# A two-layer transformer on eight batches: each batch's stages in four strands, modulations in eight small stages

### What is the reference?

```python
c_proj = silu(c) @ W_mod + b_mod                      # layer 0: six rows of D for each batch
shift_a, scale_a, gate_a, shift_m, scale_m, gate_m = split(c_proj, 6)
x = x + gate_a * (attn(modulate(ln(x), shift_a, scale_a)) @ W_proj + b_proj)
x = x + cross(ln(x) @ W_qc + b_qc, ln(context) @ W_kvc + b_kvc) @ W_cproj + b_cproj
x = x + gate_m * (gelu_tanh(modulate(ln(x), shift_m, scale_m) @ W_mlp1 + b_mlp1) @ W_mlp2 + b_mlp2)
# layer 1: every norm has gamma, beta = split(c @ ln_w.T + ln_b); rope on q and k; exact gelu
x = x + attn(rope(q), rope(k), v) @ sa_out_w.T
x = x + cross(rope(q), rope(context @ k_w.T), context @ v_w.T) @ ca_out_w.T
x = x + gelu(adaln(x) @ ffn_w1.T + ffn_b1) @ ffn_w2.T + ffn_b2
```

### What was edited?

A batch's list is split into four strands: the second channel tile of the attention (its `s`, `maxT`, `p`, `pv`, `mix`), the side work (`v`, `cstats`, `context`, `ctx_k`, `ctx_v`, `bias`), the gate rows and modulations, and the rest. Each strand of each slot is a queue of its own, and queue n * 4 + s holds strand n of slot s; queue 12 holds the gate rows and modulations. A new `MERGE` and a new `PLACES` give another order and other banks. The two modulation stages become eight, two for layer 0 and six for layer 1, each with two of the column tiles. Partners are now also kept apart by `mix`, `norm`, `add`, `krope` and `qrope` between them. Waits are added where a stage could count on its own queue's order before: `v` waits for its `ln`, and the first score of either channel tile waits for q and k. Only the first rows of the tables are shown.

```diff
--- before.py
+++ after.py
@@ -31,6 +31,7 @@
 PAIR = 2 * HD
 MAXIMA = 5
 IDLE_PRODUCTS = (8, 3)
+STRANDS = 4
 MODS = 6 * D // P
 NORMS = {(0, 0): (D, 0), (0, 2): (4 * D, 3 * D), (1, 0): (6 * D, 7 * D), (1, 1): (8 * D, 9 * D), (1, 2): (10 * D, 11 * D)}
 PRE = {(0, 0): 0, (0, 1): 1, (0, 2): 2, (1, 2): 3}
@@ -81,71 +82,90 @@
         out += ln(l, 0)
         out += self_in(l)
         if (b, l) == (0, 0):
-            out += [("gate_rows", b), ("mods", b, 0)]
+            out += [("gate_rows", b)] + [("mods", b, 0, i) for i in range(2)]
         out += self_attention(l)
         if (b, l) == (0, 0):
-            out += [("mods", b, 1)]
+            out += [("mods", b, 1, i) for i in range(2 * SITES)]
         out += ln(l, 1) + cross_in(l) + [("ctx_k", b, l), ("ctx_v", b, l)] + cross_attention(l)
         out += ln(l, 2) + [("bias", b, l, 2)] + [("up", b, l, j) for j in range(FT // 2)] + [("down", b, l), ("add", b, l, 2)]
     return out + [("store", b)]
 
 MERGE = (
-    (0, 2), (1, 2), (0, 1), (1, 1), (0, 1), (3, 3), (1, 1), (0, 1), (2, 3), (1, 5), (0, 1), (1, 2), (0, 1), (1, 2), (0, 1), (1, 3),
-    (3, 1), (0, 3), (3, 1), (0, 2), (3, 1), (1, 1), (0, 2), (2, 1), (3, 1), (1, 1), (3, 3), (1, 4), (2, 1), (3, 2), (1, 1), (3, 1),
...
+    (1, 3), (0, 2), (2, 2), (12, 1), (3, 2), (1, 1), (0, 1), (2, 1), (12, 1), (3, 1), (1, 1), (0, 1), (1, 1), (3, 1), (12, 1), (1, 2),
+    (5, 1), (3, 1), (2, 1), (1, 2), (3, 1), (5, 2), (1, 1), (0, 1), (7, 1), (5, 1), (9, 1), (7, 1), (1, 1), (7, 1), (0, 1), (3, 1),
+    (1, 1), (3, 2), (2, 1), (1, 2), (3, 1), (11, 1), (1, 1), (4, 1), (9, 1), (5, 1), (8, 1), (0, 2), (3, 1), (1, 2), (4, 1), (5, 1),
+    (2, 1), (5, 1), (0, 1), (7, 1), (3, 2), (4, 1), (8, 1), (5, 1), (4, 1), (9, 1), (5, 1), (0, 1), (7, 1), (5, 1), (2, 1), (11, 1),
...
 )
 
 
+def strand(st):
+
+    if st[0] in ("s", "maxT", "p", "pv", "mix") and st[4] == 1:
+        return 1
+    if st[0] in ("gate_rows", "mods"):
+        return 3
+    return 2 if st[0] in ("v", "cstats", "context", "ctx_k", "ctx_v", "bias") else 0
+
+
 def plan():
 
-    queues = [[st for b in range(s, B, SLOTS) for st in batch_stages(b)] for s in range(SLOTS)]
+    queues = [[st for b in range(s, B, SLOTS) for st in batch_stages(b) if strand(st) == n] for n in range(STRANDS) for s in range(SLOTS)]
     order = []
     for s, count in MERGE:
         order += queues[s][:count]
@@ -158,13 +178,13 @@
 
 
 PLACES = (
...
 )
 
 
@@ -185,9 +205,15 @@
                 of[first], first = st, None
             else:
                 first = st
-        elif st[0] in ON_TENSOR:
+        elif st[0] in ON_TENSOR or st[0] in ("mix", "norm", "add", "krope", "qrope"):
             first = None
     return of
+
+
+def mod_tiles(l, i):
+
+    at = (3 * D // P if l == 0 else MODS) + i * KT
+    return slice(at, at + KT)
 
 
 class Places:
@@ -539,7 +565,7 @@
                     sp.wait_ge(gates_out, 16)
                     for n in range(SLOTS):
                         load_gates(n)
-                elif st == ("mods", b, 1):
+                elif st == ("mods", b, 1, 2 * SITES - 1):
                     brought(sp, st)
                     load_weights("w_mlp1")
                 elif st == ("ctx_v", b, 0):
@@ -628,7 +654,7 @@
                 if (l, i) not in NORMS:
                     reads(a.activation(xT[s][:], ps, ACT.Copy), key)
                     return
-                act.wait_ge(mod_all_ready, 3 if l else 1 if i == 0 else 2)
+                act.wait_ge(mod_all_ready, 3 + 2 * SITES if l else 1 if i == 0 else 3)
                 scale, shift = (at // P for at in NORMS[(l, i)])
                 for kk in range(KT):
                     last = a.activation(xT[s][:, kk, :], ps[:, kk, :], ACT.Identity, scale=mod_all[:, scale + kk, b:b + 1],
@@ -684,7 +710,7 @@
                 if n:
                     act.wait_ge(probs_used[buf], n)
                 else:
-                    act.wait_ge(mod_all_ready, 2)
+                    act.wait_ge(mod_all_ready, 3)
                     act.wait_ge(gates_out, 16)
                 at = 2 * (u % 2)
                 rows = P if c == SELF else S
@@ -917,13 +943,12 @@
                 brought(dve, key)
                 d.tensor_tensor(gate[:, :, 1], gate[:, :, 0], g_bias[:, 2 * D:4 * D].rearrange("p (n d) -> p n d", n=2), ALU.mult).then_inc(gates_ready, 1)
 
-            def mods(b, l):
-
-                key = ("mods", b, l)
+            def mods(b, l, i):
+
+                key = ("mods", b, l, i)
                 ps = one(full(dve, key))[:, 0:2 * MODS * B].rearrange("p (c b) -> p c b", b=B)
-                c = slice(3 * D // P, 5 * D // P) if l == 0 else slice(MODS, 2 * MODS)
-                n = c.stop - c.start
-                reads(d.tensor_tensor(mod_all[:, c, :], ps[:, c, :], mod_bias[:, c].unsqueeze(2).to_broadcast([P, n, B]), ALU.add), key)
+                c = mod_tiles(l, i)
+                reads(d.tensor_tensor(mod_all[:, c, :], ps[:, c, :], mod_bias[:, c].unsqueeze(2).to_broadcast([P, KT, B]), ALU.add), key)
                 brought(dve, key)
                 d.memset(spare[:], 0.0).then_inc(mod_all_ready, 1)
 
@@ -1034,6 +1059,7 @@
 
             def self_v(b, l):
                 s, key = b % SLOTS, ("v", b, l)
+                brought(pe, ("ln", b, l, 0))
                 ps = one(free(pe, key))
                 for t in range(NT):
                     for kk in range(KT):
@@ -1090,7 +1116,7 @@
             def scores(b, l, c, m, u):
 
                 s, key = b % SLOTS, ("s", b, l, c, m, u)
-                if (m, u) == (0, 0):
+                if u == 0:
                     qk_ready(b, l, c)
                 ps = two(free(pe, key))
                 if c == SELF:
@@ -1200,17 +1226,16 @@
                         last = t_.matmul(ps[:, n * D:(n + 1) * D], silu[:, 3, kk, :], w_mod[:, kk, at:at + D], start=(kk == 0), stop=(kk == KT - 1))
                 fills(last, key)
 
-            def mods(b, l):
-                key = ("mods", b, l)
+            def mods(b, l, i):
+                key = ("mods", b, l, i)
+                if l == 1 and i == 0:
+                    pe.wait_ge(w_ln_load, 16 * SITES)
                 ps = one(free(pe, key))
-                if l == 0:
-                    for c in range(3 * D // P, 5 * D // P):
+                for n, c in enumerate(range(*mod_tiles(l, i).indices(2 * MODS))):
+                    if l == 0:
                         last = mod_cols(ps, w_mod, c, c * P)
-                else:
-                    pe.wait_ge(w_ln_load, 16 * SITES)
-                    for i in range(SITES):
-                        for c in range(2 * D // P):
-                            last = mod_cols(ps, w_ln[i], MODS + i * (2 * D // P) + c, c * P, row=0)
+                    else:
+                        last = mod_cols(ps, w_ln[i // 2], c, (i % 2) * D + n * P, row=0)
                 fills(last, key)
 
             def keep_going(bank, times):
```

More of the change, by code:

```diff
@@ L160 @@
 PLACES = (
-    "010120260241260124160270460426704260142046240670246026724042702420402642364206454604604630462046706042530261421234612640"
-    "102346024167421604246034501246340236420146016420102124010246320123423232301240676427606210641620140624605406214261621426"
-    "024064560235602560260242646052640260201260216402460202364034602614026142161264014502610246126042304210462301264021624107"
-    "601640123046102102132320123206326036423234604212401260124024602064202640260164214614267024024601420623643064064204624603"
-    "602454065236032304261246126416210642301264016420467230640124610264306240652532346232643012320123010232043230421460120260"
-    "450146042102043240346034603042634026402460620461026042642642641624062402463406336042506426034620620164260346203546024602"
-    "46701642064506241023146064230241067142012301232323230101010"
+    "012102136402346024162072406420623604062460246260426024603643064560460462046701407304207404204540402406520642601260201401"
+    "426014624067246701640246012034030461306424062306432014602164021320143530101230102301046264034601420461016404216024164217"
+    "241426042064162414623124604262012406241264264562145261460246420674264023602410724072304260346206420674230142604210641264"
+    "562406704621426540154501201246016401021460106410641420412602640624042012024604260421624164274027207427402601642062464214"
+    "526402640124206570265472056246046201406240126403240620164023146301643240364206412101240160423012301010123204610641014620"
+    "123062043240623460562454620426036436042406246240324602450626024602426502560256042320642014620236402463403453046142601264"
+    "06241260450462054230640640264012463201642301232010102301010101023"
 )
```

### What did one profiled run look like?

One profiled execution on the slowest core, in us unless ns is written; L12 is line 12 of the kernel. 1 busy time (PEld: TensorE's weight loads), 2 busy tenths in 40 slices (PEclk: granted clock), 3 DMA queues, 4 the chain that ended last, 5 costly groups with the idle time before them and its releaser, 6 DMA issues.

```text
span 830.7 us, 16310 instructions
## 1 busy us (share of the span) xinstructions
PE 812.4 (98%) x6527; PEld 583.7 (70%) x6527; DVE 599.7 (72%) x1167; ACT 448.0 (54%) x759; POOL 211.0 (25%) x249
## 2 busy tenths in 40 slices
PE   8998899999999999999999999999999999999998
PEld 7665586778776666678877666767877666657787
DVE  5978886854868888983545878987665888998610
ACT  3266635763144766765335666775434376667631
POOL 5021223331212321422101122343321131233210
PEclk9999988999999999999999999999999999999999
DMA  9820003000100000001001000000000000000000
GB/s 306 297 77 2 1 6 110 6 26 1 45 7 26 2 1 2 2 1 31 29 1 46 2 1 5 9 7 1 1 1 1 1 1 2 2 1 2 13 13 26
DMA packets 17234, 23.13 MB, mean 28 GB/s; under 512 B 4115, under 2 KB 13312, under 8 KB 17160
## 3 DMA queue, kind: packets, MB, share of 16 engines
q1 hardware_dynamic: 15976, 21.99, 8.1%
q10 hardware_dynamic: 1184, 0.10, 0.1%
HBM read 19.95 MB, written 2.13 MB: 27 GB/s over the span
## 4 chain that ended last, share of the span: by engine, by line
PE 90%; DVE 5%; issue 2%; ACT 1%; POOL 1%; DVEq 0%; ACTq 0%; POOLq 0%
PE psum L1031 23%; PE psum L1184 13%; PE psum L1133 12%; PE psum L1163 10%; PE psum L1100 8%; PE psum L1173 6%; PE psum L1040 3%; PE psum L1108 3%; PE psum L1023 3%; PE psum L1119 2%; PE psum L1072 2%; PE psum L1064 2%; PE psum L1191 1%; ACT probs L691 1%; PE psum L1220 1%
## 5 line engine op out<-in xcount | busy, mean ns | idle before, releaser
L691 ACT ACTIVATE probs<-psum 128x1024 f32<-128x1024 f32 (+1 forms) x192 | 189.0, 1022 | 106.1 <-PE psum L1133 105.6
L865 DVE TENSOR_REDUCE nmax<-psum 128x4 f32<-128x1024 f32 (+1 forms) x192 | 201.8, 1077 | 43.4 <-PE psum L1100 37.4
L1031 PE MATMUL psum<-xT,w_up 128*128 128x256 f32 x512 | 117.9, 382 | 0.0
L1184 PE MATMUL psum<-w_down,hT 128*128 128x256 f32 x512 | 113.6, 380 | 0.0
L1031 PEld LDWEIGHTS psum<-xT,w_up 128*128 128x128 f32 x512 | 95.0, 190 | 19.8 <-issue 6.2
L1184 PEld LDWEIGHTS psum<-w_down,hT 128*128 128x128 f32 x512 | 96.4, 190 | 15.7 <-issue 2.9
L1100 PE MATMUL psum<-hT,q 32*128 32x512 f32 x512 | 104.0, 633 | 0.7 <-ACT probs L691 0.6
L708 ACT ACTIVATE hT<-psum,b_up 128x256 f32<-128x256 f32 x128 | 53.1, 472 | 63.5 <-PE psum L1031 63.3
L594 POOL TENSOR_TENSOR xhat<-xhat,q 128x512 f32<-128x512 f32 x32 | 41.3, 1291 | 132.3 <-ACT xhat L678 132.2
L594 POOL TENSOR_TENSOR xT<-xT,q 128x512 f32<-128x512 f32 x32 | 42.5, 1327 | 119.6 <-ACT xT L678 119.6
L1163 PE MATMUL psum<-probs,v 128*32 128x256 f32 x1024 | 67.6, 385 | 1.8 <-ACT probs L691 1.8
(11 more groups left out here) (115 smaller groups left out, 1212.7 us busy)
## 6 DMA issues: line engine op xcount, KB each, us to landing
gates<-gates_dram SPq DMA_DIRECT2D x8, 512.0 KB, 4.0
x<-in_x SPq DMA_DIRECT2D x8, 256.0 KB, 4.1
w_up<-in_w_up SPq DMA_DIRECT2D x2, 1024.0 KB, 7.6
w_down<-in_w_down SPq DMA_DIRECT2D x2, 1024.0 KB, 10.7
out<-x SPq DMA_DIRECT2D x8, 256.0 KB, 2.2
w_qkv<-in_w_qkv SPq DMA_DIRECT2D x2, 768.0 KB, 8.6
w_kvc<-in_w_kvc SPq DMA_DIRECT2D x2, 512.0 KB, 9.2
probs<-in_w_mod SPq DMA_DIRECT2D x1, 1024.0 KB
```

What stands on the lines that cost most here:

```text
L691: reads(a.activation(probs[0:rows, buf, at:at + 2, :], two(full(act, key))[0:rows], ACT.Exp, scale=SCALE), key)
L865: reads(d.tensor_reduce(to, src, AX.X, ALU.max, negate=True), key)
L1031: last = t_.matmul(ps[:, m * N:(m + 1) * N], w[:, kk, at + m * P:at + (m + 1) * P], xT[s][:, kk, :], start=(kk == 0), stop=(kk == KT - 1))
L1184: last = t_.matmul(ps[:, t * D:(t + 1) * D], hT[s][:, f, t * P:(t + 1) * P], w_down[l][:, f, :], start=(f == 0), stop=(f == FT - 1))
```

### How long did it take before?

| what | before |
|---|---|
| time, median of 3 runs | 833.51 us (832.12 to 835.24) |
| the profiled execution | 832.72 us, its span 830.7 us |
| mean granted TensorE clock | 0.993 |
| PE busy | 812.4 us, 98% of the span, 6527 instructions |
| DVE busy | 599.7 us, 72% |
| ACT busy | 448.0 us, 54% |
| POOL busy | 211.0 us, 25% |
| chain that ended last, PE's share | 90% |
| start of the first `ln` product on PE | 10.05 us |
| transfer of the modulation weights for `gate_rows` and `mods` issued | 6.31 us |
| start of the `gate_rows` product on PE | 26.44 us |

### Faster or slower?

The kernel needs nearly the same time, 0.49% less.

The changed kernel takes 831.41 us (median of 10 runs, 829.8 to 832.05); the kernel before took 835.15 us beside it (median of 10). The ratio is 0.9951, 95% interval 0.9937 to 0.9965: half a per cent faster, where 826 us against 833.5 (ratio 0.991) was forecast. The profile is of an execution of 829.8 us, the fastest of the ten.

The account below looks back on a forecast made before the run. The prediction took TensorE, busy for 98% of the span, to bound the kernel. Its terms, -4.6 - 4.8 - 1.5 - 3 + 6 = -7.9 us, gave 826 us, range 814 to 840.

Parts of the forecast that it names:

- The context wait: TensorE's wait for the turned context's normalized rows, 4.6 us in two pieces, would vanish as statistics run early.
- The clock: Between 80 and 200 us, the lowered granted clock and idle time, some 4.8 us, would vanish with the 4.6 us wait.
- The head: Gate rows first on TensorE, weights landing near 15 us: about 5 us lost, 2 more if clock falls; summed as +6.
- Smaller waits: TensorE's waits other than the 4.6 us for the turned context: 1.5 us of them would vanish.
- Pairs: Score units on TensorE, paired across strands by the new order: a partner saves about half of 0.96 us; 3 us gained.

### Why was the prediction right in direction and wrong in size?

The forecast was 826 us, 7.5 us less than the 833.5 known then; measured were 831.41 us against 835.15, 3.7 us less, ratio 0.9951 (0.9937 to 0.9965). The size of the gain is itself known to some 2 us only: beside the experiments the kernel before took 833.06 and 833.26 us.

What failed are three terms of the forecast: the late gate rows, counted at 6 us, cost 8.7; the smaller waits, counted as 1.5 us gained, grew by 1.4; and 3 us for more score units side by side did not come, as the order has no more of them (170 pairs for 169). The terms for the context and the clock came out in size, the clock for another cause than the one named.

**The main cause of the outcome.** Two gains and a loss. The context statistics of a batch now come long before they are needed, and layer 1's modulations no longer stand in one long stage; against that, the gate rows stand first in TensorE's order and wait for their weights. In the kernel before, early statistics alone brought 826.72 us where it took 833.06, a gain of 6.3 us: 4.6 us of context waits, and about 1.7 us by a shorter stretch at half clock. In the changed kernel, putting the gate rows behind the first projections shortened the span from 828.0 to 822.4 us (824.81 us timed), so the head takes back 5.6 us. In the changed kernel, layer 1's modulations in one stage again took 838.93 us where it took 831.41; of these 7.5 us the profile shows 3.4 as lost clock at that stage and about 2 as longer waits around it.

**The context wait: right.** The prediction took all 4.6 us of TensorE's waits for the turned context as gone, since a strand of its own lets the statistics run ahead. The changed kernel has none of them, and early statistics alone, in the kernel before, removed them as well. How they came about had not been named: GpSimd, which goes through the stages in one order, had been held 16.8 us by the late statistics, its additions then ran back to back, and VectorE's normalization of the context, 0.40 us otherwise, took 3.54 us beside three of them.

**The clock: right in size, wrong in cause.** The prediction counted 4.8 us for a lowered clock between 80 and 200 us and let it go with the context waits. In the kernel before, the clock was at 0.50 from about 119.6 to 129.8 us, which lost 5.1 us, and it fell inside layer 1's modulation stage, 48 products of 8 columns in which TensorE was never idle, 20 us after the last context wait. With the context waits removed alone, by early statistics, it still fell there and lost 3.4 us; in the changed kernel, which has no such waits, it fell again, and lost 3.4 us, once the modulations were made one stage. So the changed kernel is rid of this stretch by its small stages, and not by the context; that the term came out in size was luck. The Trainium skill's page "TensorE: Matmul & The Clock Gate", section "What's actually happening", says that the gate has two states and follows how busy TensorE has been; the rows agree on the two levels, 1.00 and 0.50 (2.4 and 1.2 GHz), but here the clock fell with no idle time recorded, so the recorded busy share alone did not foretell it.

**The head: the term was too small.** The prediction foresaw that the gate rows would wait, and counted 6 us: weights near 15 us, 5 us of wait, and 1 for the chance of a lower clock. They had landed at 17.0 us; TensorE waited 7.2 us, and the clock, down to 0.50 during that wait, made the gate rows take 3.37 us for 1.89. That is 8.7 us in the trace. The estimate divided 4.3 MB by the rates of the kernel before. The rates held (265 GB/s in the first 10 us, 354 in the next), but the stage waits for all of a group of five transfers, the last of them issued at 8.09 us, and by 17 us the queues had moved 5.1 MB (299 GB/s over 17 us): the queues also moved data that the estimate had not counted ahead. Which, no run isolates. The profiled execution is also the fastest of its kernel: seven of the ten had a mean clock of 0.993 or 0.994 and not 0.996, and in a profile of the same order (with the old rule for partners) the half clock of the head lasted until 23.2 us, not 20.0.

**Smaller waits: wrong sign.** The prediction gave 1.5 us back from the smaller waits, of which it named those on the norms (2.4 us before, 1.6 after). Leaving out the context, the head and the start, TensorE's waits add up to 8.0 us before and 9.4 us after, those on ScalarE's exponentials from 3.0 to 5.7. With the gate rows behind the first projections they came to 11.5 us. That a denser order brings TensorE sooner to what the other engines have still to do would fit both, but no run shows it.

**Pairs: nothing.** The prediction gave 3 us for more score units that run side by side. The order has 170 neighbouring pairs where it had 169; the new rule leaves 14 of the 170 not issued alternately, and with the old rule the changed kernel took 831.17 us, no difference from 831.41. TensorE's time for all score products went from 217.2 to 215.5 us, some 0.9 of it because one group of them no longer runs at half clock.

**The sum.** In the two profiled executions, -4.6 (context) - 5.1 (clock) + 8.7 (head) + 1.4 (smaller waits) is +0.4 us; their spans, 830.7 and 828.0 us, differ by -2.7 us. The other 3.1 us come from busy time at full clock: TensorE's busy time fell by 7.5 us, of which 5.1 are the clock, while the slow gate rows added 1.5; that leaves 3.9 us, against 0.8 us more of idle time outside the waits above. It is spread over several groups of products; no run isolates it, and it stays open. Nothing in the forecast stands for these 3.1 us, so it was luck that they made up for a part of what the three failed terms (2.7 + 2.9 + 3 us) had promised too much.

**What can't be added up.** A long stage can be a price and a cover at once. In the order of the kernel before, cutting the modulations into six stages made it slower, 836.06 us against 833.06, and with the early statistics 828.91 us where these alone took 826.72: TensorE, no longer held by the long stage, waited 1.6 us for row maxima still on their way over ScalarE and GpSimd, and the clock fell behind that wait too. In the changed kernel's order, where the long stage cost 838.93 us for 831.41, the cut pays.

### What carries over to other kernels?

When a lowered clock and a wait share a coarse window, split the window before pricing them together: here they lay 20 us apart and had different causes. Before moving a stage to the front of an engine that works in order, find the last transfer it waits for and charge the wait to everything behind it, with the slower clock after the wait on top. Look at what a long stage hides before cutting it up, and give work for an engine in order (here the statistics whose deviation GpSimd computes) early, since what it holds back comes out as a pile.

### What did the runs show of the hardware?

VectorE's tensor_scalar from and to SBUF on 77 x 256 fp32 took 0.40 us with GpSimd still, and 3.54 and 2.49 us when it ran into three and two GpSimd additions of 1.26 us each, ending 0.15 us after the last of them. With the statistics early, one that started 0.26 us ahead of such an addition took 0.39 us. The same operation on 128 x 256 took 0.41 us (median of 84) with no GpSimd addition beside it and 1.28 us (median of 12) with one, in the kernel before. The Trainium skill, "SBUF — State Buffer", section "SBUF: two separate sides", describes a pair of ports that the two engines share as an exclusive lock, taken by some VectorE instructions and held for a whole instruction, so that the loser blocks in full; the durations agree, and they show more than one instruction of waiting, as GpSimd's additions followed each other without a gap.

TensorE's granted clock fell from 1.00 to 0.50 while it was issuing products of 8 columns back to back, 3.2 us after the first of them in the kernel before, with no idle time recorded in the stage.
